# Attention output stores moved to ScalarE, deferred token loads, a split norm and FFN weights cast to bf16 in memory

### Which function is being tuned?

```python
def layer(x, w_attn, b_attn, w_proj, b_proj, w1, b1, w2, b2):   # x: [8, 4096, 1024]
    q, k, v = split(x @ w_attn.T + b_attn, 3)                    # 16 heads of 64
    a = softmax(causal(q @ k.T / 8)) @ v
    x = layernorm(x + a @ w_proj.T + b_proj)                     # no scale, no offset, eps 1e-5
    return layernorm(x + gelu_exact(x @ w1 + b1) @ w2 + b2)
```

### Which lines change?

The late pairs' attention output (pairs 5 to 7) is stored from ScalarE's DMA queue, as a step of its own put two units after the copy, and the load of the turned output is allowed five units after the turn. In attention, the next rows of tokens are loaded five units after a store, where they were loaded at once. The first norm becomes two steps, statistics and application, two units apart in attention. From unit 60 on, every 14 units, GpSimd's DMA queue casts a piece of wp, w1 or w2 (36 pieces, 1 MB of float32 each) into bf16 tensors in memory, and the later weight loads read those. Some constants of the planner differ: the fill's credit is at most 5 where it was 12, a pair of value tiles is followed by 1 unit of rest where it was 2, w1 pieces come 2 units apart (3), w2 pieces 3 apart (4) and from the beginning of the inside work on.

```diff
...
         self.through = False
+        self.later = []
+        self.inside_attention = True
+        self.staged = 0
         self.begun = None
...
                         self.step("load_wv", vp + 2)
-                    self.ready = self.now + 2
+                    self.ready = self.now + 1
                 return n == 7
...
         self.fill.extend((c, go, need, free) for c, go in steps)
+
+    def defer(self, units, do):
+
+        self.later.append((self.now + units, do))
+
+    def run_later(self, i=None):
+        for x in [x for x in self.later if i is None or x[0] <= i]:
+            self.later.remove(x)
+            x[1]()
...
                 rate = max(rate, total / max(1, need - 6 - i))
-            self.credit = min(self.credit + rate, max(12.0, rate))
+            self.credit = min(self.credit + rate, max(5.0, rate))
             most = max(3.0, rate)
...
         self.bank_free[u] = ("attC", k)
-        self.load(f"at{k % 4}", "attn", k)
-        if BLOCKS[k][0] == NPAIR - 1:
-            self.turned_g = BLOCKS[k][1]
+        p, g = BLOCKS[k]
+
+        def stored():
+            self.load(f"at{k % 4}", "attn", k)
+            self.step("store_at", k)
+
+        def there():
+            self.turned_g = g
             self.next_at()
+        if p < LATE:
+            stored()
+        else:
+            self.defer(2, stored)
+        if p == NPAIR - 1:
+            self.defer(5, there)
...
         for i, (p, g, j) in enumerate(UNITS):
+            self.run_later(i)
             self.unit_starts(i)
...
             if self.halves:
+                self.run_later()
                 if self.fill:
...
         while self.fill:
+            self.run_later()
             self.fill.popleft()[1]()
...
             self.turn(self.turns.popleft()[1])
+        self.run_later()
+        self.inside_attention = False
     def unit_starts(self, i):
+        if i == 60 + 14 * self.staged and self.staged < 36:
+            c = self.staged
+            self.staged += 1
+            name = "hp" if c < 4 else "h1" if c < 20 else "h2"
+            self.load(name, name)
+            self.step("stage", name, c if c < 4 else c - 4 if c < 20 else c - 20)
         qkf, vf = ("qkf", NPAIR - 1, NG - 1), ("vf", 3, NKT - 2)
...
         if self.wa_next < 8 and ("qkf", NPAIR - 1, 2) in self.at and ("vf", 3, 10) in self.at:
-            self.load_wa(i, 3)
+            self.load_wa(i, 2)
         if not self.through and qkf in self.at and vf in self.at and self.wa_next >= 8:
...
             self.next_at()
-        if self.through and 8 <= self.wa_next < 8 + HALF // 2 and i >= self.late + 4:
-            self.load_wa(i, 4)
+        if self.through and 8 <= self.wa_next < 8 + HALF // 2 and self.begun is not None:
+            self.load_wa(i, 3)
         if self.begun is not None and i == self.begun + 8:
...
     def norm1(self, n, c):
-        self.norm(n, c)
-        self.tick("normed", "x2b", n, c)
-        self.tick("normed", "aff", n, c)
-        self.step("norm1", n, c, self.x2b_free[c])
+        for what in ("stats", "stats", "mean", "var"):
+            self.tick("normed", what, n, c)
+        self.tick("pooled", "rstd", n, c)
+        self.step("norm1", n, c)
+
+        def apply():
+            self.tick("normed", "shift", n, c)
+            self.tick("normed", "x2b", n, c)
+            self.tick("normed", "aff", n, c)
+            self.step("norm1_apply", n, c, self.x2b_free[c])
+        if self.inside_attention:
+            self.defer(2, apply)
+        else:
+            apply()
...
         if m + XR < 2 * ROUNDS:
-            self.load_x(m + XR)
+            if self.inside_attention:
+                self.defer(5, lambda: self.load_x(m + XR))
+            else:
+                self.load_x(m + XR)
...
     attn_d = nc.dram_tensor("attn_s", [128, NPAIR, S], BF16, kind="Internal").ap()
+    wp_h = nc.dram_tensor("wp_h", [D, D], BF16, kind="Internal").ap()
+    w1_h = nc.dram_tensor("w1_h", [D, FF], BF16, kind="Internal").ap()
+    w2_h = nc.dram_tensor("w2_h", [FF, D], BF16, kind="Internal").ap()
     y_d = nc.dram_tensor("y_s", [S, D], F32, kind="Internal").ap()
...
                     sems["exp"], 1)
+            elif kind == "store_at" and BLOCKS[a[0]][0] >= LATE:
+                k, = a
+                p, g = BLOCKS[k]
+                act.wait_ge(*at("attC", k))
+                act(sc.dma_start(out=attn_d[:, p, QB * g : QB * g + QB], in_=attC[k % 4])).then_inc(
+                    sems[f"at{k % 4}"], 16)
             elif kind == "in_f1":
...
-        def norm(n, c):
+        def stats(n, c):
             o = 64 * (n // NB) + 32 * c
...
                 sems["normed"], 1)
+
+        def shift(n, c):
+            o = 64 * (n // NB) + 32 * c
             dve.wait_ge(*at("rstd", n, c))
...
             dve.wait_ge(*at("shift", n, c))
-            return y, lnst[:, o + 16 : o + 17], lnst[:, o + 17 : o + 18]
+            return rows(n, c), lnst[:, o + 16 : o + 17], lnst[:, o + 17 : o + 18]
...
             elif kind == "norm1":
+                stats(*a)
+            elif kind == "norm1_apply":
                 n, c, x2b_free = a
-                y, scale, shift = norm(n, c)
+                y, scale, offset = shift(n, c)
                 if x2b_free:
                     dve.wait_ge(*at(*x2b_free))
-                dve(v.tensor_scalar(x2b[:, 1024 * c : 1024 * c + 1024], y, scale, shift, ALU.mult, ALU.add)).then_inc(
+                dve(v.tensor_scalar(x2b[:, 1024 * c : 1024 * c + 1024], y, scale, offset, ALU.mult, ALU.add)).then_inc(
                     sems["normed"], 1)
                 dve.wait_ge(*at("x2b", n, c))
-                dve(v.tensor_scalar(y, y, scale, shift, ALU.mult, ALU.add)).then_inc(sems["normed"], 1)
+                dve(v.tensor_scalar(y, y, scale, offset, ALU.mult, ALU.add)).then_inc(sems["normed"], 1)
             elif kind == "xturn":
...
                 for c in range(2):
-                    y, scale, shift = norm(n, c)
-                    dve(v.tensor_scalar(y, y, scale, shift, ALU.mult, ALU.add)).then_inc(sems["normed"], 1)
+                    stats(n, c)
+                    y, scale, offset = shift(n, c)
+                    dve(v.tensor_scalar(y, y, scale, offset, ALU.mult, ALU.add)).then_inc(sems["normed"], 1)
...
                 gp.dma_start(out=wv[vp % 2], in_=wv_d[vp]).then_inc(sems[f"wv{vp % 2}"], 16)
+            elif kind == "stage":
+                name, c = a
+                if name == "h1":
+                    gp.dma_start(out=w1_h[64 * c : 64 * c + 64, :].rearrange("r (a c) -> (r a) c", a=2),
+                                 in_=w1_d[64 * c : 64 * c + 64, :].rearrange("r (a c) -> (r a) c", a=2)).then_inc(
+                        sems["h1"], 16)
+                else:
+                    to, of = (wp_h, wp_d) if name == "hp" else (w2_h, w2_d)
+                    gp.dma_start(out=to[256 * c : 256 * c + 256, :], in_=of[256 * c : 256 * c + 256, :]).then_inc(
+                        sems[name], 16)
             elif kind == "load_wp":
+                pool.wait_ge(*at("hp"))
                 pool.wait_ge(*at(*plan.wqk_done[NPAIR - 1]))
...
                 gp.dma_start(out=wpT.rearrange("p (k c) -> p k c", k=8),
-                             in_=wp_d.rearrange("(k p) c -> p k c", p=128)).then_inc(sems["wp"], 16)
+                             in_=wp_h.rearrange("(k p) c -> p k c", p=128)).then_inc(sems["wp"], 16)
             elif kind == "load_wa":
                 c, i = a
+                pool.wait_ge(*at("h1" if c < 8 else "h2"))
                 if c == 0:
...
                 if c < 8:
-                    gp.dma_start(out=w1a[c], in_=w1_d[128 * c : 128 * c + 128, 0:HA]).then_inc(sems[f"wa_{c}"], 16)
+                    gp.dma_start(out=w1a[c], in_=w1_h[128 * c : 128 * c + 128, 0:HA]).then_inc(sems[f"wa_{c}"], 16)
                 else:
...
                     gp.dma_start(out=w2a[c - 8].rearrange("p (k c) -> p k c", k=2),
-                                 in_=w2_d[r : r + 256, :].rearrange("(k p) c -> p k c", p=128)).then_inc(
+                                 in_=w2_h[r : r + 256, :].rearrange("(k p) c -> p k c", p=128)).then_inc(
                         sems[f"wa_{c}"], 16)
...
                 if which == 1:
-                    gp.dma_start(out=w1b[k], in_=w1_d[128 * k : 128 * k + 128, HA:FF]).then_inc(sems[f"wb_{c}"], 16)
+                    gp.dma_start(out=w1b[k], in_=w1_h[128 * k : 128 * k + 128, HA:FF]).then_inc(sems[f"wb_{c}"], 16)
                 else:
...
                     gp.dma_start(out=w2b[k].rearrange("p (k c) -> p k c", k=2),
-                                 in_=w2_d[r : r + 256, :].rearrange("(k p) c -> p k c", p=128)).then_inc(
+                                 in_=w2_h[r : r + 256, :].rearrange("(k p) c -> p k c", p=128)).then_inc(
                         sems[f"wb_{c}"], 16)
...
         for kind, *a in steps:
-            if kind == "turn":
-                k = a[0]
+            if kind == "store_at" and BLOCKS[a[0]][0] < LATE:
```

(1 more changed line is left out.)

### What did one profiled run look like?

How to read it: one execution, slowest core, us unless ns; L and a number is a source line. 1 busy time by engine, 2 the same in 40 slices (tenths; PEclk the granted TensorE clock), 3 DMA queues, 4 the chain that set the end, 5 groups by cost and what they waited for, 6 DMA issues and landing times.

```text
span 2325.8 us, 67751 instructions; the slowest of 8 cores (2314.8 to 2325.8 us)
## 1 busy us (share of the span) xinstructions
PE 2075.4 (89%) x31372; PEld 1287.3 (55%) x31372; DVE 821.6 (35%) x1989; ACT 1403.3 (60%) x1626; POOL 223.7 (10%) x190
## 2 busy tenths in 40 slices
PE   7899998898989985788888799998999999999997
PEld 3455555455645543455554455564556666666665
DVE  3543334435254453332333244322421313223222
ACT  1689998898989774576676688875122222222222
POOL 2000000000000002000000011111111111111110
PEclk9999999999999998899999999999999999999999
DMA  9301001000000027311111122355632122122220
GB/s 143 62 10 36 7 7 30 16 7 21 10 16 14 5 39 149 65 61 60 61 58 58 60 65 70 82 129 115 140 110 81 64 73 91 55 82 73 64 82 37
DMA packets 88378, 140.22 MB, mean 60 GB/s; under 512 B 5408, under 2 KB 61344, under 8 KB 88096
## 3 DMA queue, kind: packets, MB, share of 16 engines
q1 hardware_dynamic: 69760, 102.34, 14.0%
q0 software_dynamic: 18336, 33.56, 9.7%
HBM read 119.10 MB, written 50.33 MB: 73 GB/s over the span
## 4 chain that ended last, share of the span: by engine, by line
PE 67%; DVE 15%; ACT 12%; DMA 4%; issue 2%; POOL 1%; POOLq 0%; SPq 0%; DVEq 0%
PE ps L962 18%; PE ps L1219 13%; PE ps L1203 13%; ACT work L1235 11%; PE ps L1029 7%; PE ps L1004 6%; PE ps L1152 5%; DVE qkv L1443 2%; DVE qkv L1268 2%; DMA xT<-attn_s 1%; DVE qkv L1339 1%; DVE xT L1423 1%; DMA xT<-xb 1%; PE ps L1063 1%; DVE stat L1281 1%
## 5 line engine op out<-in xcount | busy, mean ns | idle before, releaser
L1235 ACT ACTIVATE work<-ps,cb 128x1024 bf16<-128x1024 f32 (+1 forms) x1088 | 1128.3, 1095 | 301.0 <-PE ps L1004 292.0
L1029 PEld LDWEIGHTS ps<-qkv,work 64*128 64x128 bf16 x16896 | 427.6, 96 | 346.5 <-PE ps L1029 118.5
L1029 PE MATMUL ps<-qkv,work 64*128 64x65 bf16 x16896 | 578.0, 193 | 33.7 <-DVE work L1315 16.6
L1250 ACT ACTIVATE work<-ps,b_s 128x256 bf16<-128x256 f32 x368 | 174.6, 474 | 527.7 <-PE ps L1203 527.7
L962 PE MATMUL ps<-xT,work 64*128 64x512 bf16 x1088 | 282.4, 379 | 4.3 <-DVE stat L1281 2.8
L963 PE MATMUL ps<-xT,work 64*128 64x512 bf16 x1088 | 282.5, 379 | 0.0
L962 PE MATMUL ps<-work,xT 64*128 64x256 bf16 (+1 forms) x1312 | 246.3, 312 | 35.5 <-DMA xT<-attn_s 21.0
L963 PE MATMUL ps<-work,xT 64*128 64x256 bf16 (+1 forms) x1312 | 246.4, 312 | 0.0
L1004 PE MATMUL ps<-qkv 64*128 64x512 bf16 (+3 forms) x1152 | 206.7, 365 | 18.8 <-ACT work L1235 15.8
L1443 DVE TENSOR_TENSOR qkv<-ps,qkv 128x512 f32<-128x512 f32 x80 | 49.6, 682 | 439.7 <-PE ps L1219 439.7
L1539 POOL TENSOR_TENSOR qkv<-qkv,bvb 128x1024 f32<-128x1024 f32 x64 | 150.1, 2345 | 342.5 <-DMA qkv<-x 205.8
(11 more groups left out here) (104 smaller groups left out, 2555.8 us busy)
## 6 DMA issues: line engine op xcount, KB each, us to landing
qkv<-x SPq DMA_DIRECT2D x32, 512.0 KB, 3.9
y_s<-qkv SPq DMA_DIRECT2D x32, 512.0 KB, 2.9
qkv<-y_s SPq DMA_DIRECT2D x32, 512.0 KB, 5.5
out<-qkv SPq DMA_DIRECT2D x32, 512.0 KB, 2.8
attn_s<-work SPq DMA_DIRECT2D x64, 128.0 KB, 2.1
xT<-xb POOLq DMA_DIRECT2D x7, 1024.0 KB, 45.5
xT<-attn_s SPq DMA_DIRECT2D x14, 512.0 KB, 4.3
x2t_s<-xT SPq DMA_DIRECT2D x14, 512.0 KB, 5.6
```

What stands on the lines that cost most here:

```text
L1029: m = pe(t.matmul(bank(6 + h)[:, 65 * c : 65 * c + 65], pbuf[i % NP][rows, pc : pc + 128], va[(p // 2) % 2][rows, o : o + 65], start=first ...
L1235: act(sc.activation(pb, ps, AF.Exp, bias=cb[:, 8 * p + g : 8 * p + g + 1], scale=0.125)).then_inc(sems["exp"], 1)
L1250: act(sc.activation(hbuf[ui % 4], bank(4 + ui % 2)[:, 0:TB], AF.Gelu, bias=b1[:, row : row + 1])).then_inc(sems["gelu"], 1)
```

### How fast was the old version?

| what | value |
|---|---|
| median of 3 runs | 2326.42 us (2326.22 to 2344.32) |
| the profiled execution, its own time | 2327.37 us |
| its span, slowest core (all cores 2314.8 to 2325.8) | 2325.8 us |
| PE busy | 2075.4 us, 89% of the span |
| ScalarE busy | 1403.3 us, 60% |
| VectorE busy | 821.6 us, 35% |
| GpSimd busy | 223.7 us, 10% |
| mean granted clock of the slowest core | 0.970 |
| chain that ended last: PE, DVE, ACT, DMA | 67%, 15%, 12%, 4% |
| HBM read, written | 119.10 MB, 50.33 MB |

### What was expected?

The prediction took TensorE to bound the kernel, slowed around the change by holes and its clock. Its terms, 15 + 15 + 5 + 10 + 3 - 3 = 45 us off 2326.4, gave 2281 us, range 2240 to 2318.

### Faster or slower?

Slower: a run takes 1.2% more time than it did.

The changed kernel takes 2363.37 us (median of 4 runs, 2351.49 to 2451.54), the kernel before 2326.32. The ratio of the undisturbed runs is 1.0123, 95% interval 1.0078 to 1.0168: about 1.2% or 29 us slower. (The ratio leaves out runs in which the cores of one die were slowed, the median does not.) The profiled execution took 2351.49 us; its slowest core is core 7.

A forecast was written before the change was run, and what follows sets the result against it.

The forecast's parts named there:

- the casts of wp, w1 and w2 into memory: Early, where DMA is 6% busy: some 57 MB read and written, nearly hidden, 3 us lost on late weights or stores.
- The way to the other side: Casts on GpSimd's queue burst, delaying the next pair's weights; ScalarE waits on late copies: about 2350 us; slower 0.10.
- the 24 issues: DMA issues on ScalarE, busy 272 us of 430 from 870 to 1300 us: said to cost nothing much.
- The attention tile, 15 of 31.30 us: First output projection waits for its attention tile, load 31.30 us; bf16 reads of wp and w2 halve traffic: 15 us gained.
- Stores from ScalarE, 15 us: Five waits on the turned output's copy, 28.3 us; stores no longer queue behind loads on SyncE: about 15 us gained.
- The split norm, 5 us: VectorE no longer waits for GpSimd's power ahead of masks and divisions: 5 of 29.0 us of waits gained.
- The clock, 10 us: From 870 to 1300 us, granted clock 0.89 against 0.98, about 33 us; fewer holes return 10.
- the smoother fill and the later token loads: Later token loads and a smoother fill, put together at 3 us gained.

### Why was the prediction wrong?

The forecast was 2281 us, with 2240 to 2318 as the range. The main cause of the outcome is one term of its sum: the casts of wp, w1 and w2 into memory were put at 3 us lost, "nearly hidden", because DMA is only 6% busy in the early attention. They cost 1.8% of the time, about 43 us (some 30 to 55 by the intervals): without them the changed kernel ran at 0.9940 of the kernel before, with them at 1.0123, and on the kernel before alone they gave 1.0179.

- **Where the 43 us come from.** A cast has no wait in GpSimd's program, so casts planned every 14 units went out in bursts of up to nine pieces of 1 MB in a row behind a weight load that GpSimd waited for. While such a burst is worked off, TensorE's instruction blocks come late: 23 to 39 us a core of waits with no semaphore behind them, 0 to 3 us before, and each of them over 1.5 us ended 1.0 to 1.6 us after a block of instructions had landed (62 of 62). Paced by one wait on the scores, same bytes, the waits fell to 0 to 4 us and the kernel to 2312.47 us (0.9921). Released three in a row they were 9 to 17 us and the ratio 0.9985. The waits (30.5 us in the mean) are not all of the 43 us. The rest is probably the clock: the granted clock is 0.969 and 0.971 (medians of the two dies) with the bursts and 0.977 and 0.976 without casts, which on 2087 us of PE work is, as an estimate, 14 us. The two were not measured apart.
- **The way to the other side.** The prediction's sentence on it had the bursts between GpSimd's waits and a time of about 2350 us, and gave it a chance of 0.10. That the time came out near is luck, for what it had the bursts hold up, the next pair's wqk and wv, was not held up: after the first 100 us PE waited for neither on any core. It waited for its own instructions. Its other half, ScalarE waiting on late copies, did come: eight waits, 34.7 us from 850 to 1620 us, none before, while ScalarE's waits on scores fell from 168.7 to 128.2 us. That the 24 issues cost nothing much was thus not shown; their price was not measured apart. The share of DMA time, a mean over 200 us, says nothing of what a burst does.
- **The attention tile, 15 of 31.30 us.** The wait on this tile, 21.0 us before, was gone on every core, but not by halved reads: it was gone too with wp, w1 and w2 read as float32. There PE waited for wp in its place, 17.8 us on the slowest core, and with bf16 reads and paced casts 5.2 us; that difference is what the halved reads gave. The whole of PE's waits from 850 to 1000 us went from 44.2 us before to 33.9. Yet the kernels with float32 and with bf16 reads differ by 0.2% only (0.9940 and 0.9921, intervals overlap).
- **Stores from ScalarE, 15 us.** Wrong. The 28.3 us of waits on the turned copy were laid to SyncE's queue on no row that showed it. In the trace of the kernel before and of the changed one alike the copy stands behind VectorE's own norm: two adds, the statistics, GpSimd's power and the write of the normed rows, over 7 us in a row, of which PE stands 5.6; the store comes after the copy. From 850 to 1620 us such waits were 31.8 us before and 28.5 with the stores on ScalarE and paced casts; with the other, short waits on that copy 34.4 to 34.9 us a core before and 33.1 to 34.7.
- **The split norm, 5 us.** Not found. At these holes a norm's statistics, power and application still stand in a row. VectorE waited for GpSimd's power 20.9 us in 26 waits before (850 to 1620 us) and 18.3 us in 25 in the changed kernel with paced casts; PE's waits on masking and dividing were 29.3 and 32.2 us. All PE waits from 1000 to 1620 us are 77.1 us before and 73.3 there.
- **The clock, 10 us.** From 870 to 1300 us the granted clock rose from 0.89 to 0.92 with paced casts, but from 1300 to 1600 us it fell from 0.99 to 0.96. Over the whole span the medians of the two dies went from 0.971 to 0.975 and 0.976, as an estimate some 9 to 11 us of 2075 us of PE work: the size of the term, though few of the holes that were to bring it are gone.
- **The sum without casts.** 48 us were forecast; 14 came with the casts taken out, 18 with paced ones. PE's work from 870 to 1300 us rose from 334 to 359 us with paced casts, but from 1300 to 1600 us fell from 282 to 266, so part of the work only came earlier. Much of the 14 us came where the prediction did not look: from 30 to 850 us, where of the change only the planner's constants and the casts act, PE's waits were 89.1 us a core before (mean of eight), 78.3 with the casts taken out and 78.7 with paced ones. The prediction put 3 us on the smoother fill and the later token loads together. No run tried the constants, the stores, the token loads or the norm alone.

### What carries over to other kernels?

A transfer that nobody waits for still needs a wait of its own: in an engine's queue everything behind a blocked instruction is released together, so pace background DMA against the engine that does the work, in pieces that land in a few microseconds (5.6 us in the median here when paced, 28.1 us in the bursts). Look for pauses of TensorE that the profile puts down to "issue", with no semaphore behind them, under a high DMA share; here they were late instruction fetches, and no mean DMA share shows them. Before a wait on an engine's result is laid to a queue, read the chain just before that result; it may be the engine's own work.

### What did the hardware show that was not expected?

- DMA bursts can starve TensorE of instructions: pauses of 5.6 to 7.2 us while nine cast pieces of 1 MB were in flight, one of 3.8 us just behind a single piece and a weight load. Every one of the 62 such pauses over 1.5 us (eight cores, first 850 us) ended 1.0 to 1.6 us after a 16 KB block of the instruction queue had landed. With the casts cut into 18432 packets of 1 KB in place of 576 of 32 KB the waits were no shorter (29 to 41 us a core).
- VectorE's write of the normed rows, 128x1024 float32 to bf16, takes 0.81 us, but 2.80 us for the second half round of each token round between 1000 and 1350 us, before and after the change alike. Each of these starts 0.1 us behind the start of a bias add of 2.34 us on GpSimd, and none of the writes of 0.81 us does. One in the kernel before:

```profile
1060.07 2.34 POOL L1539 TENSOR_TENSOR qkv<-qkv,bvb 128x1024 f32<-128x1024 f32 x1
1060.15 2.80 DVE L1423 TENSOR_SCALAR xT<-qkv,lnst 128x1024 bf16<-128x1024 f32 x1
1062.99 0.81 DVE L1426 TENSOR_SCALAR qkv<-qkv,lnst 128x1024 f32<-128x1024 f32 x1
```

  The Trainium skill, page "SBUF — State Buffer", section "SBUF: two separate sides", says of the port pair that VectorE and GpSimd share that the one who starts first holds it for the whole instruction; the 2.0 us more, beside 2.26 us that the add still ran, about agree with that. No run here took the add away.
